# Scattering a bin's packed odd ends in blocks of 16, 8, 4, 2 and 1 packs

### What is the reference?

```python
ei, ej = (e[0], e[1])                       # e = stack([src, dst])
x = jnp.concatenate((hi, hj, d2), axis=-1)  # hi = h[ei], hj = h[ej]
msg = jax.nn.silu(x @ mW1 + mb1)
msg = _layer_norm(msg, ln_g, ln_b)
msg = jax.nn.silu(msg @ mW2 + mb2)
agg = jax.ops.segment_sum(msg, ei, num_segments=h.shape[0])
y = jnp.concatenate((h, agg), axis=-1)
y = jax.nn.silu(y @ uW1 + ub1) @ uW2 + ub2
return h + y
```

### Which lines change?

The count of a row's packs is taken apart into bits. For each of the bits 16, 8, 4, 2 and 1 one indirect transfer scatters a block of that many packs of all rows; a row without that bit sends its block to a far area of its own. The block of 16 is sent from the front of the row. For each next block a smaller tile is filled with a copy of the front, and in the rows that have the bit 2 x size with what stands 2 x size packs further on. The places of the blocks are worked out ahead of the moves.

```diff
+CUTS = [16, 8, 4, 2, 1]
...
+        cuts = [early_sb(f"cut{size}", [H, 2 * size * PACK, WORDS]) for size in CUTS[1:]]
...
-            sp.wait_ge(scattered, 16 * (PIECES + PACKS))
+            sp.wait_ge(scattered, 16 * (PIECES + len(CUTS)))
...
-            pool.wait_ge(pack_ready, 1)
-            for n in range(PACKS):
+            nc.gpsimd.iota(cut_far[:], [[0, 1]], base=(SLOTS + FIRSTS) // PACK + 2 * CUTS[0],
+                           channel_multiplier=2 * CUTS[0], allow_small_or_imprecise_dtypes=True).then_inc(pack_consts, 1)
+            for k, cut in enumerate(CUTS):
+                nc.gpsimd.memset(cut_size[:, k:k + 1], float(cut)).then_inc(pack_consts, 1)
+            pool.wait_ge(cut_placed, 1)
+            for k, cut in enumerate(CUTS):
+                pool.wait_ge(pack_ready, k + 1)
                 nc.gpsimd.indirect_dma_start(
-                    by_pack, bass.IndirectOffsetOnAxis(ap=pack_place[:, n:n + 1], axis=0),
-                    packed[:, n * PACK:(n + 1) * PACK, :].rearrange("h e w -> h (e w)"), None).then_inc(scattered, 16)
+                    by_pack, bass.IndirectOffsetOnAxis(ap=cut_place[:, k:k + 1], axis=0),
+                    (packed if k == 0 else cuts[k - 1])[:, 0:cut * PACK, :].rearrange("h e w -> h (e w)"), None
+                    ).then_inc(scattered, 16)
...
             nc.vector.tensor_tensor(gap[:], pos[:], real_so_far[:], ALU.subtract).then_inc(packing, 1)
+            nc.vector.tensor_scalar(pack_count[:], real_so_far[:, LOOSE - 1:LOOSE], PACK - 1.0, None, ALU.add
+                                    ).then_inc(cut_step, 1)
+            dve.wait_ge(cut_step, 1)
+            for k, cut in enumerate(CUTS):
+                nc.vector.tensor_scalar(in_cuts[:, k:k + 1], pack_count[:], 3 + cut.bit_length() - 1, None,
+                                        ALU.logical_shift_right).then_inc(cut_step, 1)
+            dve.wait_ge(cut_step, 6)
+            nc.vector.tensor_scalar(has_cut[:], in_cuts[:], 1, None, ALU.bitwise_and).then_inc(cut_step, 1)
+            dve.wait_ge(pack_consts, 8)
+            nc.vector.tensor_scalar(far_to[:], cut_size[:], -2.0, cut_far[:, 0:1], ALU.mult, ALU.add
+                                    ).then_inc(cut_step, 1)
+            dve.wait_ge(cut_step, 8)
+            nc.vector.tensor_tensor(cut_to[:], in_cuts[:], has_cut[:], ALU.subtract).then_inc(cut_step, 1)
+            nc.vector.tensor_scalar(no_cut[:], has_cut[:], 0.0, None, ALU.is_equal).then_inc(cut_step, 1)
+            dve.wait_ge(cut_step, 10)
+            nc.vector.tensor_tensor(cut_to[:], cut_to[:], cut_size[:], ALU.mult).then_inc(cut_step, 1)
+            dve.wait_ge(cut_step, 11)
+            dve.wait_ge(rests_spread, 3)
+            nc.vector.tensor_scalar(cut_to[:], cut_to[:], pack_base[:, 0:1], None, ALU.add).then_inc(cut_step, 1)
+            dve.wait_ge(cut_step, 12)
+            nc.vector.copy_predicated(cut_to[:], no_cut[:], far_to[:]).then_inc(cut_step, 1)
+            dve.wait_ge(cut_step, 13)
+            nc.vector.tensor_copy(cut_place[:], cut_to[:]).then_inc(cut_placed, 1)
...
-            nc.vector.tensor_scalar(no_pack[:], pos[:].rearrange("h (n e) -> h n e", e=PACK)[:, :, 0],
-                                    real_so_far[:, LOOSE - 1:LOOSE], None, ALU.is_gt).then_inc(packing, 1)
-            dve.wait_ge(rests_spread, 3)
-            nc.vector.tensor_scalar(pack_to[:], kept["iota"][0:H, 0:PACKS], pack_base[:, 0:1], None, ALU.add
-                                    ).then_inc(packing, 1)
-            dve.wait_ge(packing, done + 3)
-            nc.vector.copy_predicated(packed[:, :, 1], beyond[:], none[:]).then_inc(packing, 1)
-            dve.wait_ge(pack_consts, 3)
-            nc.vector.copy_predicated(pack_to[:], no_pack[:], pack_far[:]).then_inc(packing, 1)
-            dve.wait_ge(packing, done + 5)
-            nc.vector.tensor_copy(pack_place[:], pack_to[:]).then_inc(pack_ready, 1)
+            dve.wait_ge(packing, done + 1)
+            nc.vector.copy_predicated(packed[:, :, 1], beyond[:], none[:]).then_inc(pack_ready, 1)
+            dve.wait_ge(pack_ready, 1)
+            source = packed
+            for k, cut in enumerate(CUTS[1:]):
+                nc.vector.tensor_copy(cuts[k][:, 0:2 * cut * PACK, :], source[:, 0:2 * cut * PACK, :]
+                                      ).then_inc(cut_copied, 1)
+                dve.wait_ge(cut_copied, k + 1)
+                rest_size = min(PACKS - 2 * cut, 2 * cut) if k == 0 else 2 * cut
+                nc.vector.copy_predicated(
+                    cuts[k][:, 0:rest_size * PACK, :].rearrange("h e w -> h (e w)"),
+                    has_cut[:, k:k + 1].broadcast_to([H, rest_size * PACK * WORDS]),
+                    source[:, 2 * cut * PACK:(2 * cut + rest_size) * PACK, :].rearrange("h e w -> h (e w)")
+                    ).then_inc(pack_ready, 1)
+                dve.wait_ge(pack_ready, k + 2)
+                source = cuts[k]
```

More of the change, by code:

```diff
@@ L282, in nodes_and_sort @@
         loose = early_sb("loose", [H, P // 2, PIECE, WORDS])
+        over_loose, at[0] = at[0], pay_at
+        cuts = [early_sb(f"cut{size}", [H, 2 * size * PACK, WORDS]) for size in CUTS[1:]]
+        assert at[0] <= over_loose
+        at[0] = over_loose
         packed = early_sb("packed", [H, LOOSE, WORDS])
@@ L290, in nodes_and_sort @@
         beyond = early_sb("beyond", [H, LOOSE], I32)
[L291 to L294, removed]
+        cut_size = early_sb("cut_size", [H, len(CUTS)])
+        cut_far = early_sb("cut_far", [H, 1])
+        pack_count = early_sb("pack_count", [H, 1], I32)
+        in_cuts = early_sb("in_cuts", [H, len(CUTS)], I32)
+        has_cut = early_sb("has_cut", [H, len(CUTS)], I32)
+        no_cut = early_sb("no_cut", [H, len(CUTS)], I32)
+        cut_to = early_sb("cut_to", [H, len(CUTS)])
+        far_to = early_sb("far_to", [H, len(CUTS)])
+        cut_place = early_sb("cut_place", [H, len(CUTS)], I32)
         pos = early_sb("pos", [H, LOOSE])
@@ L355, in nodes_and_sort @@
         packing = sem("packing")
+        cut_step = sem("cut_step")
+        cut_placed = sem("cut_placed")
+        cut_copied = sem("cut_copied")
         pack_ready = sem("pack_ready")
@@ L515, in _ @@
             nc.gpsimd.memset(none[:], -1.0).then_inc(pack_consts, 1)
-            nc.gpsimd.iota(pack_far[:], [[1, PACKS]], base=(SLOTS + FIRSTS) // PACK, channel_multiplier=PACKS,
-                           allow_small_or_imprecise_dtypes=True).then_inc(pack_consts, 1)
-            pool.wait_ge(pack_ready, 1)
-            for n in range(PACKS):
+            nc.gpsimd.iota(cut_far[:], [[0, 1]], base=(SLOTS + FIRSTS) // PACK + 2 * CUTS[0],
[5 more added lines that the diff above has]
+                pool.wait_ge(pack_ready, k + 1)
                 nc.gpsimd.indirect_dma_start(
-                    by_pack, bass.IndirectOffsetOnAxis(ap=pack_place[:, n:n + 1], axis=0),
-                    packed[:, n * PACK:(n + 1) * PACK, :].rearrange("h e w -> h (e w)"), None).then_inc(scattered, 16)
+                    by_pack, bass.IndirectOffsetOnAxis(ap=cut_place[:, k:k + 1], axis=0),
+                    (packed if k == 0 else cuts[k - 1])[:, 0:cut * PACK, :].rearrange("h e w -> h (e w)"), None
+                    ).then_inc(scattered, 16)
         @block.scalar
```

### What did one profiled run look like?

One profiled execution on the slowest core, in us unless ns is written; L12 is line 12 of the kernel. 1 busy time (PEld: TensorE's weight loads), 2 busy tenths in 40 slices (PEclk: granted clock), 3 DMA queues, 4 the chain that ended last, 5 costly groups with the idle time before them and its releaser, 6 DMA issues. The chain is left out here.

```text
span 2552.8 us, 55644 instructions
## 1 busy us (share of the span) xinstructions
PE 1908.0 (75%) x13030; PEld 1737.7 (68%) x13031; DVE 1885.8 (74%) x5661; ACT 1695.0 (66%) x3530; POOL 1569.6 (61%) x1664
## 2 busy tenths in 40 slices
PE   0001299002999999999999999999999986729980
PEld 0000288002999999999999999999999864529980
DVE  8997287022888888888888888888888755747766
ACT  4431022012899999999999999999999844538860
POOL 0005777745777777777777777777777625745660
PEclk9999999555999999999999999999999998959995
DMA  5000144004433434334343433333333745534548
GB/s 169 0 0 8 31 142 142 19 11 122 114 119 115 117 113 116 118 113 117 117 115 116 115 118 116 111 119 116 116 115 114 93 143 173 158 121 139 157 139 303
DMA packets 172465, 287.14 MB, mean 112 GB/s; under 512 B 36999, under 2 KB 95391, under 8 KB 172116
## 3 DMA queue, kind: packets, MB, share of 16 engines
q0 software_dynamic: 60672, 139.93, 19.8%
q1 hardware_dynamic: 100292, 138.30, 17.9%
q10 hardware_dynamic: 11408, 7.86, 1.0%
HBM read 222.53 MB, written 63.22 MB: 112 GB/s over the span
## 5 line engine op out<-in xcount | busy, mean ns | idle before, releaser
L1142 POOL DMA_INDIRECT landed<-b_rows,dst_row x838 | 828.0, 988 | 246.1 <-issue 218.6
L1274 PE MATMUL ps_z<-w_hi,t_hi 128*128 128x256 f32 x1676 | 547.5, 327 | 0.5 <-DVE t_lo L1351 0.5
L1298 DVE TENSOR_TENSOR node_rows<-node_rows,ps_agg 126x256 f32 x838 | 349.7, 417 | 215.6 <-PE ps_agg L1261 214.7
L1275 PE MATMUL ps_z<-w_lo,t_hi 128*128 128x256 f32 x1676 | 468.9, 280 | 0.0
L1276 PE MATMUL ps_z<-w_hi,t_lo 128*128 128x256 f32 x1676 | 468.3, 279 | 0.0
L1182 ACT ACTIVATE rows<-rows,shift,rstd_m 128x256 f32<-128x256 f32 x838 | 455.4, 597 | 0.0
L1261 PE MATMUL ps_agg<-msgs,onehot 128*126 128x256 f32 x1676 | 430.4, 379 | 0.0
L499 POOL DMA_INDIRECT sorted_edges<-pay,place x245 | 241.8, 987 | 285.5 <-DVE place L857 205.2
L1200 ACT ACTIVATE t_hi<-ps_rt 128x512 fp32r<-128x512 f32 x419 | 250.2, 597 | 125.5 <-PE ps_rt L1249 125.5
L1274 PEld LDWEIGHTS ps_z<-w_hi,t_hi 128*128 128x128 f32 x1676 | 316.1, 189 | 12.5 <-DVE t_lo L1351 0.9
L1275 PEld LDWEIGHTS ps_z<-w_lo,t_hi 128*128 128x128 f32 x1676 | 316.0, 189 | 10.7
(11 more groups left out here) (336 smaller groups left out, 3690.6 us busy)
## 6 DMA issues: line engine op xcount, KB each, us to landing
onehot_t<-tile_words SPq DMA_DIRECT2D x209, 252.0 KB
x_e<-by_expert SPq DMA_DIRECT2D x56, 260.0 KB, 2.8
landed<-b_rows,dst_row POOLq DMA_INDIRECT x838
y_back<-y_rows SPq DMA_DIRECT2D x49, 252.0 KB
xh_rows<-xh_out SPq DMA_DIRECT2D x50, 129.9 KB
xh_row_up<-xh_rows SPq DMA_DIRECT2D x50, 129.9 KB
b_rows<-b_out SPq DMA_DIRECT2D x50, 126.0 KB
u_rows<-u_out SPq DMA_DIRECT2D x50, 126.0 KB
```

Source lines behind the costliest of these rows:

```text
L1142: nc.gpsimd.indirect_dma_start(landed[r % LAND][:, i, :], None, dram["b_rows"], bass.IndirectOffsetOnAxis(ap=dst_row[:, r, i:i + 1], axis= ...
L1274: pe.matmul(z, t_hi[:, k, i, c, :], w2_hi[:, c, :], start=(c == 0), stop=False)
L1275: pe.matmul(z, t_hi[:, k, i, c, :], w2_lo[:, c, :], start=False, stop=False)
L1298: nc.vector.tensor_tensor(sums, sums, ps_agg[r % 2][0:BIN, i * D:(i + 1) * D] .rearrange("p (o f) -> p o f", o=1), ALU.add).then_inc(added, 1)
```

### How fast was the old version?

| | |
|---|---|
| time, median of 3 runs | 2558.06 us (2557.22 to 2559.05) |
| profiled execution, its own time | 2554.5 us |
| its span in the trace | 2552.8 us |
| busy share PE / DVE / ACT / POOL | 75% / 74% / 66% / 61% |

### What was expected?

The prediction took packing, GpSimd's scatters one after another and the sorted edges' read as a chain alone on the path. Nineteen steps less, 24.4 us, minus 1.8 us on VectorE gave 22.6 us less: 2535.6 us, range 2532.5 to 2540.5.

### What happened to the run time?

The kernel now needs 0.98% less time.

| | before | after |
|---|---|---|
| time, median of 4 runs | 2557.64 us (2556.45 to 2559.05) | 2533.01 us (2531.12 to 2533.59) |
| span of the profiled execution | 2552.8 us | 2530.7 us |
| from VectorE's first operation on the odd ends to the read of the sorted edges | 50.17 us | 27.72 us |

The ratio after to before is 0.9902, 95% interval 0.9889 to 0.9915: 24.6 us less.

A forecast was written before the change was run, and what follows sets the result against it.

The forecast's parts named there:

- 19 x 1.283 = 24.4: GpSimd's scatters of the odd ends: nineteen of 24 steps go, five stay, 24.4 us less on the path.
- That width costs nothing: Indirect transfers: time does not seem to follow row size; 128-byte rows took 981 ns, 1 KB rows 957 ns.
- The prediction's way to the other side: GpSimd's scatters: time grows with packs moved, 31/24 of 30.8 us, 9 us more; kernel about 2569 us; slower 0.03.
- The VectorE chain, first term missed: VectorE ahead of the moves: about 14 small operations at 0.1 to 0.2 us each add some 2.4 us.
- The VectorE chain, second term missed: VectorE behind the last blanking: the work on pack places goes, about 0.6 us less.
- 1.8 was forecast: Start of the first scatter: about 1.8 us later, from VectorE's added operations less the place work it loses.
- The copies hide: Four copies and four predicated copies: about 0.8 us per scatter, less than GpSimd's 1.28, so they add no time.
- The 2.2 us from the last scatter to the read: Last scatter's start to the sorted edges' read: stays 2.2 us, as the last scatter again has 128-byte rows.
- The likeliest value: Time of the whole kernel after the change: 2535.6 us; faster by over 0.2% was given 0.95.

### Why was the prediction right in sum, and where two of its terms missed?

**What set the gain.** GpSimd issues the indirect transfers one after another while all other engines wait for the read behind the last of them (in the kernel before VectorE stood idle for 34.69 us and ScalarE for 41.78 before that read's data came), and each transfer of 100 rows costs it one step of 1.28 us, be a row 128 bytes wide or 2048. Five in place of 24 make 5.19 us from the first to the last in place of 29.57: 24.38 us less, where 19 x 1.283 = 24.4 was forecast. With the five blocks split again into 31 single packs, and all else of the change kept, the stretch from VectorE's first operation on the odd ends to the read of the sorted edges grew by 33.9 us and the kernel took 2570.04 us, slower than the kernel before at 2555.69 on the same chip. The merging of the transfers is the cause.

**That width costs nothing** was read from two groups of the trace before, 981 ns for 128-byte rows and 957 ns for rows of 1 KB. The wider of the two was a gather, and rows of 2048 bytes lay beyond both. It held for GpSimd all the same: 1.03 us with rows of 2048 bytes. The prediction's way to the other side, a cost that grows with the packs moved and makes the kernel slower at about 2569 us, fell with that: 16 packs a row cost one step as a single pack does. With 16 rows in each transfer in place of 100 the instruction still took 0.84 us of 0.98.

**The VectorE chain, first term missed.** The prediction had 2.4 us for the small operations ahead of the moves. It is 1.86 us: operations that do not depend on each other start 0.08 us apart, so the five shifts together took 0.40.

**The VectorE chain, second term missed.** The prediction had 0.6 us back for the place work taken away behind the last blanking. Nothing came back: GpSimd's first scatter starts 0.89 us after the blanking ends, where before it started 0.32 us after the cast that was last, 0.56 us after the blanking; from the start of the comparison that marks the places to blank to the first scatter it is 2.25 us, before 2.21. Before, the place work cost 0.29 us ahead of the blanking and 0.24 behind it; both are gone, and GpSimd waits as much longer. Why it does is not shown; it waits there for two semaphores, where the kernel before has one. The two misses nearly cancel: the first scatter comes 1.90 us later after VectorE's first operation on the odd ends (20.33 us, before 18.43), where 1.8 was forecast. That the difference of two mis-sized terms came out right was luck.

**The copies hide**, as forecast: all eight operations that fill the smaller tiles took 2.81 us, about 0.7 for each of the four scatters that need them (0.8 forecast), and each scatter followed the last at the bare 0.30 us.

**The 2.2 us from the last scatter to the read** was kept (2.20, before 2.17), with the reason forecast, that the last block has 128-byte rows again. With the block of 16 packs scattered alone the read came 3.26 us after the start, so with a wide block last the forecast would have missed by about 1 us. The Trainium skill, page "Perfetto Trace Analysis", section "DMA Instruction — SWDGE (GPSIMD)", says that the recorded end of such an instruction is the end of writing descriptors and not of moving data. The trace agrees: 1.02 us on record, data moving from 1.5 to 2.8 us behind the start, 3.26 us to the read that waits for the data.

**The sum.** Forecast 22.6 us; the traced stretch lost 22.45 (50.17 to 27.72). The medians differ by 24.6 us, with an interval of the ratio that makes 22 to 28 us. The profiled executions differ by 22.1 us in span: the read of the odd ends was issued 1.32 us earlier, came back 0.36 us sooner, and all that follows the read of the sorted edges to the end was 2.0 us longer, all of it behind the last gather of the message stage (522.0 us from there to the end before, 524.1 after). The 2 us between trace and medians are not shown to come from the change. The profiled execution of the kernel before took 2554.5 us, 3.1 under its median, that of the kernel after 2532.45, 0.6 under. Repeated runs of the kernel before differ by 2.6 us in one set and by 4.8 in the other, and the kernel after with its first copy on ScalarE took 21.9 us less than the kernel before beside it, in one run. The likeliest value itself is 0.1 us off its own sum: 2558.06 less 22.6 is 2535.5, not 2535.6.

### What carries over to other kernels?

Where one engine issues many small indirect transfers in a row on the path, count the instructions and not the bytes: scattering by the bits of a count turns n transfers into about log n (24 into five here), and the copies that this needs can run beside the issuing. Send the wide blocks first: the extra 1.06 us that rows of 2048 bytes take until the read then hides behind the small ones; the other order was not tried. Read from the trace before whether another indirect transfer with wider rows takes the same time; that one row decided the forecast here.

### What did the runs show of the hardware?

- An indirect transfer took GpSimd about 0.84 us with 16 rows and 0.98 us with 100, 0.97 to 1.03 us with 100 rows of 128 to 2048 bytes in the kernel after, and 0.30 us lay between two in a row.
- With 100 rows the DMA engines began to move data 1.5 us behind the start of the transfer, and were done at 1.8 us with 128-byte rows and at 2.8 us with rows of 2048 bytes; the read that waited for it was issued 0.4 to 0.5 us later.
- After a semaphore from VectorE, ScalarE started in 0.03 us, and GpSimd's first transfer in 0.89 us, in the kernel after and in three kernels made from it (0.79 with 16 rows a transfer); in the kernel before it was 0.32 us. Neither the width of the rows (128 bytes with the blocks split) nor VectorE's copy (on ScalarE, or left out) changed the 0.89. The Trainium skill, page "DMA: Bandwidth & Descriptors", section "SWDGE vs HWDGE vs iDMA", says that VectorE in a two-port mode locks GpSimd out of the memory where it writes descriptors; here the wait was the same with no VectorE operation in it (561.51 to 562.40 with the first block alone), so that is not its cause. In these kernels GpSimd waits for two semaphores ahead of the first transfer, in the kernel before for one. Another transfer fits this: the first scatter of the pieces, which stands behind three waits in the kernels before and after alike, started 0.86 and 0.85 us behind the VectorE cast that released it (208.83 to 209.69, and 207.25 to 208.10). That the number of waits is the cause was not tried.
- Both kernels with 31 transfers had a message stage longer by 4 to 6 us (1427.9 and 1428.5 us from first to last gather, against 1422.8 to 1423.7 in the other four), though that stage has the same code in all. The loss is spread over the stage: in three stretches of 300 us in its middle TensorE ran 2112 to 2116 matmuls each there, 2117 to 2123 in the other four, at a granted clock of 1.00 (2.4 GHz) in all. The cause was not tried and stays open.
